# Key chunks, queries and a pair's maxima moved from the prologue into the first step of an attention kernel

## The edit

Three of the four `k1` chunks, `q 1`, the maxima of pair 1 and the score units 2 and 3 of pair 0 move from the prologue into the first step; the maxima of pair 2 move into the second. The values come ahead of `k1`. The weights of `k0` and the image columns come in a small load of their own (78 columns of float32; the load before had 326), the other keys' weights come in a last one, and the first chunk of the transposed context is loaded and multiplied in two halves. GpSimd copies half of the stacked key weights, and its fill of `k_stack` comes after its copy of the stacked query weights. All four `k1` chunks use one PSUM bank, the values use four banks. The maximum of a pair is kept in two columns of a PSUM bank. The values and their image columns are read by one instruction on each engine, and GpSimd then copies the image columns. The first 36 warm-up matmuls are 20 (`WARM` counts each twice in the trace).

```diff
@@ -97,9 +97,10 @@
         cT_raw = sb("cT_raw", [P, NE, TK], F32)
         c_rows = sb("c_rows", [P, NT, E], F32)
-        keys_sb, wk_plain, col_sb = bundle("keys_sb", keys_in, (NE, C), (1, 6))
+        first_sb, wk_first, ip_cols, col_sb = bundle("first_sb", first_in, (NE, QUAD * DH), (NE, IP), (1, 6))
+        keys_sb, wk_rest = bundle("keys_sb", keys_in, (NE, C - QUAD * DH))
         query_sb, wq_plain, xT_sb = bundle("query_sb", query_in, (MG, C), (MG, S))
-        values_sb, ip_cols, wv_ip, ident32 = bundle("values_sb", values_in, (NE, IP), (NE, C + IP), (1, P))
+        values_sb, wv_ip, ident32 = bundle("values_sb", values_in, (NE, C + IP), (1, P))
         image_sb, wkip_sb, wvip_sb, x_sb, smask_sb = bundle("image_sb", image_in, (NE, C), (NE, C), (1, C), (1, 1))
         output_sb, wout_sb, own_head_sb = bundle("output_sb", output_in, (MG, C), (MG, HEADS * IP))
         bout_sb = sb("bout_sb", [1, C], F32)
...
@@ -115,7 +116,7 @@
         k_stack = sb("k_stack", [P, QUADS, TK], F16)
         q_stack = sb("q_stack", [P, QUADS, S], F16)
         aug = sb("aug", [P, 2, NT, W_ALL], F16)
-        v_parts = sb("v_parts", [P, 2, NT, C], F16)
+        v_parts = sb("v_parts", [P, 2, NT, C + IP], F16)
         qT_sb = sb("qT_sb", [CG, MG, S], F32)
         ip_sq = sb("ip_sq", [P, NE, IP], F32)
         ip_rep = sb("ip_rep", [P, NE, HEADS * IP], F32)
...
@@ -127,7 +128,6 @@
         ip_scores = sb("ip_scores", [P, HEADS, IP], F32)
         mx = sb("mx", [P, 2, NCH], F32)
-        mx1 = sb("mx1", [P, 2], F32)
         max_cols = sb("max_cols", [P, P], F16)
         q_max = sb("q_max", [P, S], F16)
         p_32 = sb("p_32", [P, 2, NT, S], F32)
...
@@ -152,11 +152,13 @@
         sc_ps = [psum(f"sc_ps{i}", [P, 2, 512], F32) for i in range(2)]
         max_ps = psum("max_ps", [P, 2, 512], F32)
         val_ps = [psum(f"val_ps{i}", [P, 512], F32) for i in range(2)]
-
-
-        keys_landed, query_landed, values_landed, image_landed, output_landed, bout_landed = (sem(n) for n in (
-            "keys_landed", "query_landed", "values_landed", "image_landed", "output_landed", "bout_landed"))
-        cT_in = [sem(f"cT_in{c}") for c in range(NCH)]
+        mx1 = max_ps[:, 1, 510:512]
+
+
+        first_landed, keys_landed, query_landed, values_landed, image_landed, output_landed, bout_landed = (sem(n) for n in (
+            "first_landed", "keys_landed", "query_landed", "values_landed", "image_landed", "output_landed", "bout_landed"))
+        C_CUT = [slice(0, KC // 2), slice(KC // 2, KC)] + K_CUT[1:]
+        cT_in = [sem(f"cT_in{i}") for i in range(len(C_CUT))]
         rows_in = [sem(f"rows_in{h}") for h in range(3)]
         pro_pe, pro_act, pro_dve, pro_pool = (sem(n) for n in ("pro_pe", "pro_act", "pro_dve", "pro_pool"))
...
@@ -191,37 +193,41 @@
         def stages_of(text):
             return [tuple(int(w) if w.isdigit() else w for w in stage.split()) for stage in text.split(",")]
-        PE_ORDER = stages_of("""k0 0, q 0, k0 1, k0 2, m 0 0, k0 3, m 0 1, norms, k1 0, m 0 2, k1 1, m 0 3, k1 2, k1 3,
-            turn 0, q 1, s 0, v 0, s 1, m 1 0, v 1, m 1 1, v 2, s 2, m 1 2, v 3, s 3, m 1 3, v 4""")
-        ACT_ORDER = stages_of("""k0 0, q 0, k0 1, k0 2, k0 3, k1 0, rows 0, k1 1, rows 1, k1 2, k1 3, q 1, rows 2, s 0, v 0,
-            s 1, v 1, v 2, s 2, v 3, v 4, s 3""")
-        DVE_ORDER = stages_of("""k0 0, q 0, k0 1, k0 2, m 0 0, k0 3, m 0 1, norms, k1 0, m 0 2, k1 1, m 0 3, parts 0, k1 2,
-            k1 3, turned 0, q 1, rows 2, lo 0, v 0, m 1 0, v 1, m 1 1, v 2, m 1 2, v 3, lo 2, v 4, m 1 3, parts 1, lo 3""")
-        POOL_ORDER = stages_of("squares, unit, scale 0, rows 0, scale 1, rows 1, lo 1, first 0, first 1, values 1")
+        PE_ORDER = stages_of("""norms, k0 0, k0 1, q 0, k0 2, m 0 0, m 0 1, k0 3, v 0, m 0 2, v 1, m 0 3, turn 0, v 2, s 0, v 3,
+            s 1, v 4, k1 0""")
+        PE_FIRST = stages_of("k1 1, k1 2, k1 3, q 1")
+        ACT_ORDER = stages_of("""k0 0, k0 1, q 0, k0 2, k0 3, rows 0, v 0, rows 1, v 1, rows 2, v 2, s 0, v 3, s 1, v 4, k1 0,
+            s 2, k1 1, s 3, k1 2, k1 3, read 0, q 1""")
+        DVE_ORDER = stages_of("""norms, k0 0, k0 1, q 0, k0 2, m 0 0, m 0 1, k0 3, m 0 2, m 0 3, parts 0, v 0, turned 0, v 1, rows 1,
+            v 2, rows 2, lo 0 0, v 3, v 4, k1 0, lo 0 2, m 1 0, k1 1, lo 0 3, m 1 1, k1 2, m 1 2, k1 3, m 1 3, parts 1, turned 1,
+            q 1, lo 1 0""")
+        POOL_ORDER = stages_of("rest, identity, unit, scale 0, rows 0, first 0, first 1, lo 1, values 1")
         def tally(order):
             return {name: i + 1 for i, name in enumerate(order)}
-        UNCOUNTED = ("m", "turn", "parts", "turned", "s", "lo", "squares", "first", "values")
+        UNCOUNTED = ("m", "turn", "parts", "turned", "s", "lo", "read", "identity", "rest", "first", "values")
         PE_AT, ACT_AT, DVE_AT, POOL_AT = (
             tally([stage for stage in order if stage[0] not in UNCOUNTED])
-            for order in (PE_ORDER, ACT_ORDER, DVE_ORDER, POOL_ORDER))
+            for order in (PE_ORDER + PE_FIRST, ACT_ORDER, DVE_ORDER, POOL_ORDER))
         BANKS = {("norms",): val_ps[1][:, 512 - IP:512], ("q", 0): sc_ps[0][:, 0, :], ("q", 1): max_ps[:, 1, :]}
         BANKS.update({("k0", c): sc_ps[1][:, c % 2, :] for c in range(NCH)})
-        BANKS.update({("k1", 0): val_ps[0], ("k1", 1): sc_ps[1][:, 0, :], ("k1", 2): val_ps[0], ("k1", 3): val_ps[1]})
-        BANKS.update({("v", i): val_ps[i % 2] for i in range(5)})
-        BANK_BEFORE = {("k0", 2): ("k0", 0), ("k0", 3): ("k0", 1), ("k1", 1): ("k0", 2), ("k1", 2): ("k1", 0), ("k1", 3): ("norms",),
-                       ("v", 0): ("k1", 2), ("v", 1): ("k1", 3), ("v", 2): ("v", 0), ("v", 3): ("v", 1),
-                       ("v", 4): ("v", 2)}
+        BANKS.update({("k1", c): val_ps[1] for c in range(NCH)})
+        BANKS.update({("v", 0): val_ps[0], ("v", 1): val_ps[1], ("v", 2): sc_ps[1][:, 0, :], ("v", 3): max_ps[:, 1, :],
+                      ("v", 4): max_ps[:, 0, :]})
+        BANK_BEFORE = {("k0", 2): ("k0", 0), ("k0", 3): ("k0", 1), ("v", 1): ("norms",), ("v", 2): ("k0", 2),
+                       ("k1", 0): ("v", 1), ("k1", 1): ("k1", 0), ("k1", 2): ("k1", 1), ("k1", 3): ("k1", 2)}
+        VALUES_AFTER = [("v", 0), ("k1", NCH - 1)]
         def max_banks(m, c):
             return sc_ps[0] if m == 0 and c % 2 == 1 else max_ps
-        MAX_AFTER = {(1, 0): ("q", 1)}
+        MAX_AFTER = {(1, 0): ("v", 4)}
+        SCORES_AFTER = {(0, 1): ("v", 2)}
         V_PER = 3
         V_LAST = (NT + V_PER - 1) // V_PER - 1
...
@@ -295,6 +301,10 @@
         FIRST_VALUES = ((("v", 2), slice(0, 3 * V_PER)), (("v", V_LAST), slice(3 * V_PER, NT)))
+        def image_columns(engine, slots):
+
+            return engine.tensor_copy(aug[:, :, slots, IP0:ONE0], v_parts[:, :, slots, C:C + IP])
+
         FIRST_STARTS = [slots.start for _, slots in FIRST_VALUES]
         def columns_of(n):
...
@@ -309,7 +319,7 @@
                         [(1, name) for name in POST[:8] + ["textT"] + POST[8:] + ["probsT", "y"]])
         PE_POST = tally([("text", 0), ("project", 0), ("text", 1), ("project", 1), ("probs",), ("ip",)])
-        WARM = 18
+        WARM = 10
         def step_work(m):
...
@@ -326,18 +336,24 @@
             def score(n, places, lo_places):
                 for u in range(UNITS):
                     work.append((places[u], 3, "s", n, u))
-                    if not lo_on_pool(n, u):
+                    if lo_places[u] is not None and not lo_on_pool(n, u):
                         work.append((lo_places[u], 4, "lo", n, u))
             if m == 0:
-                work.extend([(2, 0, "turn", 1), (2, 1, "rows", 1)])
-                score(1, (4, 8, 13, 17), (9, 0, 19, 20))
-                maximum(2, (8, 13, 17, 21), None)
-                work.append((21, 2, "parts", 2))
+                work.extend([(2, 3, "s", 0, 2), (4, 0, "k1", 1), (6, 3, "s", 0, 3), (8, 0, "k1", 2), (10, 0, "k1", 3)])
+                maximum(1, (5, 7, 9, 11), 14)
+                work.append((14, 2, "q", 1))
+                score(1, (15, 18, 21, 24), (None, None, None, None))
             elif m == 1:
-                work.extend([(2, 0, "turn", 2), (2, 1, "rows", 2)])
-                score(2, (4, 8, 13, 17), (9, 0, 20, 24))
-                maximum(3, (4, 8, 13, 17), 24)
+                work.extend([(0, 4, "lo", 1, 2), (1, 4, "lo", 1, 3)])
+                maximum(2, (3, 6, 9, 12), 14)
+                score(2, (15, 18, 21, 24), (20, 0, None, None))
+                maximum(3, (15, 18, 21, 24), None)
+                work.append((24, 2, "parts", 3))
+            elif m == 2:
+                work.extend([(2, 0, "turn", 3), (2, 1, "rows", 3), (3, 4, "lo", 2, 2), (5, 4, "lo", 2, 3)])
+                score(3, (4, 8, 13, 17), (9, 0, 20, 24))
+                maximum(4, (4, 8, 13, 17), 24)
             elif m + 1 < PAIRS:
                 score(m + 1, (1, 6, 11, 16), (7, 0, 20, 24))
                 if m + 2 < PAIRS:
...
@@ -363,10 +379,8 @@
```

(119 more changed lines are left out.)

## The computation

```python
q   = heads(x @ W_q);  k_t = heads(text @ W_k);  v_t = heads(text @ W_v)   # 20 heads of 8, 1597 text rows
probs_t  = softmax(q @ k_t^T * 8**-0.5)
text_out = probs_t @ v_t
scores   = q @ (ip @ W_k_ip)^T * 8**-0.5                                   # ip: the last 4 context rows
qsem     = l2norm(probs_t @ text)                                          # 256 channels per head
sem      = qsem @ l2norm(ip)^T
probs_ip = softmax(scores + 0.5 * sem) * spatial_mask
out      = (text_out + probs_ip @ (ip @ W_v_ip)) @ W_out + b_out + x
```

## Where the time went without the edit

| What | Value |
|---|---|
| time, median of 3 runs | 162.23 us (161.21 to 162.49) |
| time of the profiled execution, and its span | 161.95 us, 160.1 us |
| busy: TensorE, VectorE, ScalarE, GpSimd | 146.5, 95.9, 87.8, 54.0 us |
| chain that ended last, by engine | PE 70%, DVE 12%, issue 6%, ACT 4%, DMA 3%, POOL 2% |
| TensorE busy, 30 to 35 us, and granted clock | 2.36 us, 0.84 |
| TensorE busy, 40 to 45 us, and granted clock | 2.92 us, 0.86 |
| TensorE busy, 60 to 72 us, and granted clock | 12.00 us, 1.00 |
| GpSimd residual `p_lo` (128x1024), mean of one | 2126 ns |

### Profiler output for the unedited kernel

How to read it: one execution, slowest core, us unless ns; L and a number is a source line. 1 busy time by engine, 2 the same in 40 slices (tenths; PEclk the granted TensorE clock), 3 DMA queues, 4 the chain that set the end, 5 groups by cost and what they waited for, 6 DMA issues and landing times.

```text
span 160.1 us, 3229 instructions; the slowest of 8 cores (156.9 to 160.1 us)
## 1 busy us (share of the span) xinstructions
PE 146.5 (91%) x1297; PEld 109.5 (68%) x1297; DVE 95.9 (60%) x171; ACT 87.8 (55%) x178; POOL 54.0 (34%) x57
## 2 busy tenths in 40 slices
PE   7999969679499999999999999999999999999932
PEld 7854429477357767777778777777777787888711
DVE  0436794964917957867578676775776744343151
ACT  3024544917248459486693884857938764810110
POOL 8921699250105307105143061141510610626010
PEclk9999999969969999999999999999999999999995
DMA  4999301222222250000000000000000000000000
GB/s 86 188 275 306 125 17 24 40 40 40 40 46 41 41 157 8 0 4 0 0 6 0 0 4 0 0 4 0 0 4 2 0 4 0 0 4 0 0 2 20
DMA packets 4621, 6.12 MB, mean 38 GB/s; under 512 B 867, under 2 KB 4014, under 8 KB 4606
## 3 DMA queue, kind: packets, MB, share of 16 engines
q1 hardware_dynamic: 4222, 5.48, 15.0%
q10 hardware_dynamic: 384, 0.43, 1.0%
HBM read 4.55 MB, written 0.08 MB: 29 GB/s over the span
## 4 chain that ended last, share of the span: by engine, by line
PE 70%; DVE 12%; issue 6%; ACT 4%; DMA 3%; POOL 2%; POOLq 0%; DVEq 0%
PE val_ps L923 19%; PE val_ps L924 16%; PE val_ps L926 15%; PE sc_ps L793 5%; PE max_ps L872 4%; PE sc_ps L893 4%; DMA keys_sb<-in_keys 3%; DVE mx L669 3%; PE val_ps L813 2%; POOL rnorm L452 2%; DVE p_lo L287 2%; DVE max_cols L595 1%; DVE aug L595 1%; PE max_ps L784 1%; DVE wk_stack L257 1%
## 5 line engine op out<-in xcount | busy, mean ns | idle before, releaser
L923 PE MATMUL val_ps<-aug,p_hi 128*128 128x269 f16 (+1 forms) x260 | 72.4, 282 | 1.8 <-DVE aug L595 1.8
L924 PE MATMUL val_ps<-aug,p_hi 128*128 128x269 f16 (+1 forms) x260 | 72.0, 280 | 0.0
L926 PE MATMUL val_ps<-aug,p_lo 128*128 128x269 f16 x240 | 67.2, 280 | 0.0
L669 DVE TENSOR_REDUCE mx<-max_ps 128x2 f32<-128x800 f32 (+1 forms) x38 | 37.6, 989 | 24.3 <-PE max_ps L872 24.3
L537 ACT ACTIVATE p<-sc_ps 128x1024 f32<-128x1024 f32 (+1 forms) x40 | 34.7, 868 | 16.0 <-PE sc_ps L893 15.7
L293 POOL COPY aug<-v_parts 128x208 f16<-128x208 f16 (+2 forms) x21 | 9.4, 449 | 80.4 <-PE val_ps L924 72.9
L539 ACT ACTIVATE p_hi<-sc_ps 128x1024 f16<-128x1024 f32 (+1 forms) x40 | 34.7, 868 | 0.0
L923 PEld LDWEIGHTS val_ps<-aug,p_hi 128*128 128x128 f16 (+1 forms) x260 | 25.4, 98 | 10.2 <-issue 2.4
L924 PEld LDWEIGHTS val_ps<-aug,p_hi 128*128 128x128 f16 (+1 forms) x260 | 25.6, 99 | 3.8
L926 PEld LDWEIGHTS val_ps<-aug,p_lo 128*128 128x128 f16 x240 | 23.6, 99 | 4.4
L287 DVE TENSOR_TENSOR p_lo<-p,p_hi 128x1024 f16<-128x1024 f32 x20 | 24.7, 1235 | 0.2
(11 more groups left out here) (110 smaller groups left out, 129.5 us busy)
## 6 DMA issues: line engine op xcount, KB each, us to landing
c_rows<-in_ctx SPq DMA_DIRECT2D x3, 512.0 KB, 10.4
cT_raw<-in_ctxT SPq DMA_DIRECT2D x3, 416.0 KB, 8.4
k_stack<-k_hi SPq DMA_DIRECT2D x32, 26.0 KB
k_stack<-k_lo SPq DMA_DIRECT2D x16, 26.0 KB
image_sb<-in_image SPq DMA_DIRECT2D x1, 400.5 KB, 4.6
cT_raw<-in_ctxT SPq DMA_DIRECT2D x1, 349.0 KB, 9.6
values_sb<-in_values SPq DMA_DIRECT2D x1, 232.0 KB, 9.6
query_sb<-in_query ACTq DMA_DIRECT2D x1, 180.0 KB, 8.0
```

Source lines behind the costliest of these rows:

```text
L669: nc.vector.tensor_reduce(mx[:, :, c], max_banks(m, c)[:, :, 0:n], AX.X, ALU.max).then_inc(max_free, 1)
L923: nc.tensor.matmul(acc, hi, x_hi, start=(s == 0), stop=False)
L924: last = nc.tensor.matmul(acc, hi, x_lo, start=False, stop=(s == NT - 1))
L926: nc.tensor.matmul(acc, p_lo[:, par, a, s, :], x_hi, start=False, stop=False)
```

## Forecast, written ahead of the run

TensorE was taken to bound the kernel: 11.8 us won less 8.2 us of moved work leaves 3.6; 3.6 - 1 - 1 + 0.5 is about 2 us gained, giving 160.2 us, 8 times in 10 between 157.4 and 163.2.

## Measured

| What | Before | After |
|---|---|---|
| time, median | 161.82 us (161.21 to 162.49, 4 runs) | 164.72 us (164.31 to 165.45, 4 runs) |
| profiled execution: time, span | 161.95 us, 160.1 us | 165.08 us, 163.2 us |
| first value product, slowest core | 42.34 us | 28.52 us |

The account below looks back on a forecast made before the run.

Parts of the forecast that it names:

- The first value product comes earlier by 11.8 us, at about 30.5 us.: Ahead of the first value product: with less VectorE work before it, it comes at about 30.5 us, 11.8 us earlier.
- The half microsecond for the small first load: At the start: the small first load saves perhaps 0.5 us, since the context's later chunks set the pace.
- What moves costs 8.2 us of TensorE.: First two steps: three key chunks, other queries, second pair's four maxima and two score units cost about 8.2 us of TensorE.
- About 1 us of waiting in the first step, for the shared bank and GpSimd's residual.: First step: key chunks share one bank and GpSimd's residual follows the last value columns, about 1 us of waiting.
- Up to 1 us for the third pair, because the copies of the keys come late.: Third pair's maxima, at about 51 us: twelve key copies, 8 us to issue from about 42 us, cause up to 1 us waiting.
- The fill of the key stack delays the values by 1.5 us.: Ahead of the first values: GpSimd's 5.64 us fill runs behind the first load; TensorE rests some 1.5 us, inside the 30.5.
- The way to the other side: Late fill (rest past 3 us), halved clocks, late key copies: 4 to 5 us lost, 163.5 us; slower by over 1%: 0.17.

## Review

### Why the prediction was wrong

The forecast was 160.2 us, faster by about 2 us, within 157.4 to 163.2 us; the kernel took 164.72 us against 161.82 us. The main cause: TensorE waits for VectorE's reductions of the second and third pair's maxima, which the change pushed out of the prologue and the first step to places where they come late. With these reductions cut from 400 to 16 columns and nothing changed on TensorE, the kernel took 161.72 us, 3.0 us less, with a ratio to the kernel before of 1.0023 (0.9975 to 1.0071) in place of 1.0188: nearly the whole loss. It is not the only term that could have paid for it, as the steps below show.

- **The first value product comes earlier by 11.8 us, at about 30.5 us.** Held: it came at 28.5 us on the slowest core, and 11.5 us earlier when two cores with full clock in the steps are compared (40.50 and 29.01 us). The half microsecond for the small first load is in the trace (on the slowest cores the last chunk of the first heads' keys starts at 12.84 us, before at 13.39 us), but it is part of these 11.5 us, and the sum added it once more.
- **What moves costs 8.2 us of TensorE.** This step failed too, by its size: it was about 10.3 us. Two things were missed. The third pair's maxima also moved, and the sum left them out, since in the kernel before they run beside a pair's scores at no charge. And a chunk that runs alone between value products costs 0.35 us: moving 24 chunks of the kernel before by one slot, away from the scores, made it 8.4 us slower. Eight chunks stand alone after the change, 3.0 us, where 1.2 us were counted. With the columns of these chunks cut to 16 as well, the kernel with short reductions took 1.1 us less.
- **About 1 us of waiting in the first step, for the shared bank and GpSimd's residual.** The mechanism was right and the size off: 1.57 us for the residual on a core with full clock (1.91 us on the slowest) and 0.53 us for the bank, 2.1 us in place of about 1 us. Another 0.62 us for the second pair's maxima, which the forecast had not named, makes 2.7 us. Putting the residual ahead of the copy of the last value columns gave 1.7 us back (162.98 us), of which the wait itself is about 1 us.
- **Up to 1 us for the third pair, because the copies of the keys come late.** This is the step that failed in its mechanism. On the slowest core the twelve copies had been issued by 52.2 us and the first chunk ran at 54.36 us without a wait. The waits of the third pair, 1.27 and 0.90 us, and 0.9 us for the fourth and fifth behind it, were for VectorE. It rested 2.44 us for ScalarE's exponentials, then made the second pair's residuals (1.42 and 0.47 us), which stand ahead of the reductions in its order, and then four reductions of 0.99 us for each of two pairs; and the third pair's maxima are due two slots after their last chunk (a slot is three products, 0.35 us), where the kernel before gave seven. That order and these places were in the plan of the step, and the forecast priced only TensorE's side of the move. Whether it would have been enough to put the reductions ahead of the residuals was not tried.
- **The fill of the key stack delays the values by 1.5 us.** It did not: it ended at 12.1 us on the slowest core and at 12.98 us on core 0, and on both GpSimd then waited for the load of the value weights, 0.62 and 1.66 us. On core 0 the first values waited 1.41 us for the unit rows, so a rest of that size was there, but the load set it.
- **The way to the other side** named late copies of the keys and a clock that halves more often. It gave nearly the right time, 163.5 us, mostly with the wrong reasons, and that is luck. One part of it came: on the slowest core the clock halved in the first step, and a key chunk took 2.93 us in place of 1.56 us. But the rest ahead of the first values stayed under 3 us, the copies were in time, and over the whole kernel the mean clock of the cores was higher, 0.975 to 0.992 after the change and 0.962 to 0.977 before it, so the clock hid part of the loss.

The sum with measured terms, on the two cores with full clock in the steps: 11.5 us won ahead of the first product, less 10.3 us of TensorE's own work and 5.5 us more waiting, is 4.3 us lost, the difference of their spans (161.2 and 156.9 us). The forecast's terms are 12.3 us won with the first load, 8.2 us of work and 2 us of waiting: the waits are 3.5 us off, the work 2.1 us, and what was won 0.8 us. The slowest cores lie closer, 163.2 and 160.1 us, since the slowest core of before had two stretches of half clock.

Could the moves be undone one by one to get the time back? Two of them could not. With the other keys put back ahead of the first product alone, the kernel took 167.84 us: on a core with full clock it spans 1.3 us more than the changed kernel, with new waits of 1.77, 0.38 and 0.38 us between the second pair's maxima, which the key chunks had kept apart. With the third pair's maxima put back into the first step too, it took 171.64 us. Both runs also had stretches of half clock behind 40 us, on seven and on all eight cores, so their full distance is not owed to the waits. What stays open is how much of it is.

### What to carry to other kernels

Work that leaves a prologue does not stop needing its second engine: before a stage is moved into a full step, lay the reader's work in that step out in time as well (here four reductions of 0.99 us a pair, and two pairs in one step), not only the matmuls: when each piece can start, what stands ahead of it in its engine's order and what that waits for, and how soon the result is due. The sum alone would not have shown it, as VectorE was busy 8.05 of 11 us there, and 7.90 of 11 us before the change. A small matmul that runs for nothing beside another in other rows of the array has a price as soon as it stands alone, so note what each one is paired with before moving it. And when every step takes one pair, a pair that is taken out of the prologue has to be caught up with in some step, which then has two.

### What was not expected of the hardware

- A chunk of 24 rows and 400 columns is free beside scores of another pair and costs 0.33 to 0.35 us alone (8.0 us for 24 by the spans of two cores with full clock, 8.4 us by the median times).
- The granted clock fell to 0.50, its level of 1.2 GHz, with little rest before it. On core 2 of the run with the other keys put back ahead of the first product, the longest wait in the step before it was 1.77 us, and the clock then stayed at 0.50 through ten microseconds in which TensorE was busy 5.00 of 5.00 us, twice. In the same run core 0 had nearly the same waits and kept 1.00. The Trainium skill, in "TensorE: Matmul & The Clock Gate", Part 1, tells of this gate as one that halves the clock after idle time and gives it back under sustained work; here the clock came back only behind the long stretch (0.94 between 55 and 60 us), and two cores with like waits fared differently.
- An instruction's place in its engine's order matters: the same GpSimd residual (2.12 us) held TensorE 1.46 to 1.91 us or 0.50 to 0.95 us on the eight cores, by whether it stood behind or ahead of a copy that takes 0.2 us but waits for VectorE.
